# Last stage of a two-layer kernel: VectorE takes an output job one scan later, and the gate's activation moves one step

**Trace summary.** How to read it: one execution, slowest core, us unless ns; L and a number is a source line. 1 busy time by engine, 2 the same in 40 slices (tenths; PEclk the granted TensorE clock), 3 DMA queues, 4 the chain that set the end, 5 groups by cost and what they waited for, 6 DMA issues and landing times. The chain is left out here.

```text
span 1704.9 us, 41228 instructions
## 1 busy us (share of the span) xinstructions
PE 1576.8 (92%) x13088; PEld 878.9 (52%) x13088; DVE 1445.7 (85%) x3106; ACT 1193.4 (70%) x1871; POOL 1346.4 (79%) x760
## 2 busy tenths in 40 slices
PE   4879998856999999999999999999999999889988
PEld 3435654433555555555555555555555555455666
DVE  8878988995889889888998989889898898576766
ACT  6536444546888888888888888888888888634531
POOL 6676846976999998999998998998999998543545
PEclk9899999987999999999999999999999999899999
DMA  5467866788999999999999999999999999300110
GB/s 172 141 178 190 223 163 176 197 227 183 200 191 232 197 188 233 192 198 225 200 194 220 206 191 222 205 188 225 198 201 204 233 194 164 94 19 7 25 32 25
DMA packets 735176, 296.52 MB, mean 174 GB/s; under 512 B 630192, under 2 KB 697778, under 8 KB 735104
## 3 DMA queue, kind: packets, MB, share of 16 engines
q1 hardware_dynamic: 732304, 292.17, 77.3%
q0 software_dynamic: 2048, 3.15, 0.9%
q10 hardware_dynamic: 768, 0.53, 0.1%
HBM read 101.34 MB, written 58.85 MB: 94 GB/s over the span
## 5 line engine op out<-in xcount | busy, mean ns | idle before, releaser
L1297 POOL TENSOR_TENSOR probs_lo<-probs 128x1024 bf16<-128x1024 f32 x512 | 955.8, 1893 | 102.5 <-ACT probs L1247 76.1
L1247 ACT ACTIVATE probs<-scores,neg_max 128x1024 f32<-128x1024 f32 x512 | 586.9, 1147 | 162.9 <-DVE neg_max L1160 161.0
L1160 DVE CUSTOM_DVE_ANT_0 scores<-score_ps,bias_tab 128x1024 f32<-128x1024 f32 x512 | 608.0, 1221 | 45.4 <-issue 41.6
L1066 PE MATMUL score_ps<-x 128*128 128x512 bf16 x1024 | 309.7, 384 | 40.6 <-DMA x<-qk_parts 20.4
L1105 PEld LDWEIGHTS turn_ps<-ident_bf,probs 128*128 128x128 bf16 x4096 | 250.9, 98 | 61.3 <-issue 1.4
L1105 PE MATMUL turn_ps<-ident_bf,probs 128*128 128x128 bf16 x4096 | 271.4, 219 | 0.0
L1124 PE MATMUL pv_ps<-probs_t_hi,v_hi_lo 128*64 128x512 bf16 x2048 | 257.4, 383 | 0.0
L1254 ACT COPY probs_t_hi<-turn_ps 128x1024 bf16<-128x1024 bf16 x256 | 253.6, 991 | 1.2 <-PE turn_ps L1105 1.2
L1071 PE MATMUL score_ps<-x 64*128 64x512 bf16 x1024 | 208.7, 382 | 0.0
L438 POOL TENSOR_TENSOR qk_parts<-rotated,qk_parts 128x1024 bf16<-128x1024 f32 x64 | 136.5, 2136 | 69.1 <-ACT qk_parts L864 68.7
L1176 DVE COPY probs_t_hi<-turn_ps 128x1024 bf16<-128x1024 bf16 x256 | 175.4, 685 | 2.4 <-PE turn_ps L1105 2.3
(11 more groups left out here) (237 smaller groups left out, 2245.9 us busy)
## 6 DMA issues: line engine op xcount, KB each, us to landing
x<-qk_parts SPq DMA_DIRECT2D x192, 256.0 KB, 3.4
qk_parts<-qk_parts SPq DMA_DIRECT2D x252, 128.0 KB, 2.6
v_hi_lo<-v_parts SPq DMA_DIRECT2D x64, 256.0 KB, 3.2
bias_tab<-bias_by_distance SPq DMA_DIRECT2D x64, 240.0 KB, 3.9
v_parts<-bias_tab SPq DMA_DIRECT2D x52, 256.0 KB, 3.5
probs_t_lo<-probs_lo SPq DMA_TRANSPOSE x512, 3.4
v_stacked<-v_three SPq DMA_DIRECT2D x72, 32.0 KB, 2.0
g<-in_x SPq DMA_DIRECT2D x4, 512.0 KB, 6.4
```

The source lines that it names most:

```text
L1066: pe.matmul(sp_[n % 2][:, cs], QB[s][:, q], KK[s][:, cs], start=True, stop=False)
L1160: v.tensor_tensor_reduce(SB[n % 2][:], sp_[n % 2][:], TB[s][:, j:j + S], -SCALE, 3.0e38, ALU.add, ALU.min, neg_max[:, n % 16:n % 16 + 1]). ...
L1247: act.activation(PR[n % NP][:], SB[n % 2][:], ACT.Exp, bias=neg_max[:, m:m + 1], scale=-1.0, accum_out=row_sum[:, m:m + 1]).then_inc(exped, 1)
L1297: g.tensor_tensor(LQ[n % NL][:], PR[n % NP][:], PRB[n % NP], ALU.subtract).then_inc(low_made, 1)
```

**Starting point.**

| | us |
|---|---|
| median of 3 runs | 1705.5 |
| lowest, highest | 1703.99, 1708.77 |
| profiled execution, its own time | 1706.62 |
| its span | 1704.9 |
| the last stage in it (from about) | 1465 to the end |

**Reference program.**

```python
# second layer: x + s * silu(g), s from a recurrence, g from a routed network
lc   = sigmoid(tanh(xn @ cs_w1.T + cs_b1) @ cs_w2.T + cs_b2)
lam  = clip(sigmoid(decay)[None, None] * (1.0 + 0.2 * lc[..., None]), 0.0, 0.9995)
def step(state, inp):                       # over T, for each b, h
    qt, kt, vt, dt = inp
    state = state * dt[..., None] + kt[..., None] * vt[:, :, None, :]
    return state, einsum('bhe,bhef->bhf', qt, state)
s = y @ o_w.T                               # y: the outputs of the scan

top1 = argmax(softmax(xn @ gate_W.T + gate_b))
for i in range(8):                          # experts differ by a rank-4 term
    inter = relu(xn @ wi_W.T + wi_b + (xn @ lora_A[i].T) @ lora_B[i].T)
    g    += (top1 == i) * (inter @ wo_W.T + wo_b)
out = x + s * silu(g)
```

**Change tried.** VectorE no longer takes an output job in its own step: the job goes to a list and is taken in the next step, behind that step's product and scan. The other aux jobs are taken as before. The Silu of a batch is moved by one step on ScalarE, and with it the adding of the finished batch on GpSimd, which goes by the same list of steps. TensorE's order of work is the same.

```diff
-    SILU_AT = [step_of["out", 2 * b + 1, 0] + 1 for b in range(B)]
+    SILU_AT = [step_of["out", 2 * b + 1, 0] + 2 for b in range(B)]
...
             stats(1)
+            late = []
             for n in range(N):
                 scan(n)
+                for job in late:
+                    take(job)
+                late = [job for job in steps[n] if job[0] == "out"]
                 for job in steps[n]:
-                    take(job)
+                    if job not in late:
+                        take(job)
                 if n % FE == 2 and n // FE + 2 < B:
                     stats(n // FE + 2)
...
+            for job in late:
+                take(job)
             last = range(4 * (2 * B - 2), 4 * 2 * B, 4)
             v.wait_ge(gated, B)
```

**Forecast.** TensorE was taken to set the pace in the last stage. The terms -2.7 - 2.1 - 0.5 + 2.6 + 1.5 = -1.2 us led to 1704.3 us, no measurable change, range 1700.5 to 1708.5 us.

**Effect.** About level: a run takes 0.37% more time than it did.

The changed kernel takes 1714.87 us (median of 20 runs, 1702.95 to 1726.37). The kernel before, in 20 runs, takes 1709.24 us (1702.06 to 1713.77); its first three runs had a median of 1705.5. The ratio is 1.0037, with a 95% interval from 1.0021 to 1.0052: slower, by about 6 us.

A forecast was written before the change was run, and what follows sets the result against it.

The forecast's parts named there:

- the mask: Last stage, behind output job 4: TensorE's 2.77 us wait at 1648.56 for VectorE's mask should go, about -2.7 us.
- the decay: Last stage, at 1570.24: TensorE's 2.15 us wait for the decay should be cleared by the later gate, -2.1 us.
- the second gate: Last stage: second gate's Silu falls between two sigmoids, where it had been ahead of both; balance put at -0.5 us.
- the two banks: Behind outputs 0 and 1: late takes give banks back later, so TensorE's second job behind each waits, +2.6 and +1.5 us.
- TensorE sets the pace: Last stage: TensorE busy 17 to 20 of every 20 us; VectorE's 22.6 us of waits worth only TensorE's own waits.
- way to slower: GpSimd's later adding delays VectorE's scans and small operations; mask wait stays, bank waits come in full: about 1710.7 us; slower 0.07.

**Why the prediction was wrong.**

The prediction was 1704.3 us, 1.2 us less than before, with slower by over 0.3% at 0.07. The kernel became 0.37% slower (0.21 to 0.52%).

**Main cause.** The change made TensorE, the engine that sets the pace, wait more: 13.7 us in the trace of the changed kernel against 9.7 us before, counted over the last 172 to 176 us. Two things did it. First, the late take keeps one of the two PSUM banks that the small jobs share: TensorE waited 2.21 us behind output 0 and 1.16 us behind output 1. With outputs 0 and 1 alone taken in time the mean fell from 1714.72 to 1707.95 us. Second, the list of steps that delays the Silu also delays GpSimd's adding of the finished batch, which so came to run beside the router's small operations of VectorE (the router picks an expert for each token and ends in the mask). With the adding alone put back the mean fell to 1710.84 us, with both put back to 1704.72 us, 0.3% faster than the kernel before (0.12 to 0.48%).

**How much of it is the clock.** Span times mean granted clock, which takes out TensorE's stretches at half clock (0.50, 1.2 GHz), is 4.6 us higher in the changed kernel than before (standard error 0.7), and what the clock cost is 42.8 against 42.1 us, no difference. So the loss beside the kernel before is one of waits. Half clock did stand behind the 2.21 us wait in every one of the three kernels profiled with it, and at that place in none of the five without it, one trace each. What it costs on average is not shown: the kernel with the late takes alone had the wait and 13.7 us of half clock behind it in its trace, yet over its 12 runs the clock cost the same 42.1 us as before.

**The sum, term by term, from the two traces.** Forecast and measured change of TensorE's waits: the mask -2.7 and -0.5 us, the decay -2.1 and -1.8, the second gate -0.5 and +0.7, the two banks +2.6 and +2.2, +1.5 and +1.2, the waits behind the router of step 14, not in the sum, +2.6. Together -1.2 was forecast and +4.3 came.

**TensorE sets the pace, VectorE's waits are worth only what TensorE waits for them: right.** VectorE's idle time ahead of the takes fell by 22.4 us, and the kernel got slower.

**The wait for the mask goes, -2.7 us: wrong, and the step that failed.** It was 2.77 us before and 2.24 us after. The sum counted the earlier scan but gave the router's operations no added length, while the moved adding stretched them: in step 22 three lines of them (L1499, L1501 and the four of L1503) took 7.2 us together in the changed kernel, 3.2 us in the kernel before and 1.3 us with the adding put back, where the wait was gone. The prediction had this case as its way to slower, with about 1710.7 us, and gave slower a chance of 0.07, too little. The mechanism of that rival came true; its size was not worked out. Its own terms (the mask's wait stays, the others as in the sum) give +1.5 us and 1707.0, and the 3.7 us from there to 1710.7 had no term.

**The router of step 14: missing from the sum.** The same adding, one batch earlier, met the router there too: 10.8 us from its first operation to its last instead of 4.4, then 0.80 us of TensorE waiting for a transfer of stacked values, 1.35 us for the scan and 0.90 instead of 0.50 us ahead of output 3. With the adding put back the router took 6.6 us, so 4.2 us of the growth is the adding, and the rest is GpSimd's own product, which the router now met. From share 12 to share 15 (a share is TensorE's group of 16 matmuls that adds a step's product to the result, one for each of the 32 steps, counted from 0) 24.33 us passed instead of 21.67.

**The banks behind outputs 0 and 1, +2.6 and +1.5 us: mechanism right.** The waits were 2.21 and 1.16 us, a little less than forecast. The stretch behind output 0, from share 5 to share 6, grew by 3.49 us, because part of it ran at half clock; in two other kernels with the same wait, the late takes alone and the change with the adding put back, share 7 came 15.26 us behind share 6 instead of 10.15. A wait of TensorE was priced by its own length, without the clock behind it. The Trainium skill, in "TensorE: Matmul & The Clock Gate", section "HAM oscillation", says that a gap in TensorE's work can put its clock back to half for the work behind it; by that rule a wait can cost more than its length. The traces agree here: with the late takes alone the granted clock was 0.65 and then 0.50 in the two stretches of 5 us behind the 2.2 us wait. They also show that a wait's length doesn't decide it: waits of 2.69 and 2.71 us for the mask, in the kernel with the later gate and adding alone and in the kernel before with the adding alone one product later, were followed by full clock.

**The wait for the decay, -2.1 us: right, and worth more.** It fell from 2.15 to 0.35 us, and the half clock behind it in the kernel before went too: shares 9 to 11 took 4.75 us less in these two traces.

**The second gate, -0.5 us: wrong in sign.** This is the Silu of the next batch, which the change moved from ahead of two sigmoids of ScalarE to between them; the prediction gave no row for its -0.5. With the gate there, TensorE's wait for the decay ahead of output 4 grew from 0.52 to 1.32 us, while an earlier wait of 1.27 us for the first sigmoid stayed at 1.20, for there a table load of 1.28 us stands ahead of the sigmoid in both kernels. Shares 17 to 18 took 2.43 us more, part of it at half clock; that part isn't owed to the gate for certain, since the kernel with the late takes alone ran at half clock in the same place behind the short wait of 0.52 us, and the one with the later gate and adding alone did not behind 1.32 us.

**The level.** The prediction stood on a median of three runs, 1705.5 us; twenty runs of the same kernel gave 1709.24. Its range ended at 1708.5, below the kernel that it started from. That alone doesn't explain the miss: the change itself was forecast at -1.2 us and measured at +5.6.

Why the two halves do no harm one by one (late takes alone 0.9998, gate and adding alone 0.9999) is only partly shown: with late takes alone the mask came in time and paid for the bank waits, and with gate and adding alone the wait for the decay and its half clock paid for the router. In the full change the mask's gain was lost. By span times clock the halves are 0.5 and 2.5 us longer than before, 3.0 in sum, and the full change 4.6. By the mean time the full change is 5.4 us above the sum of its halves, 1.6 of it in span times clock and 3.8 in the clock's cost (error 2.1): the 3.1 us that the clock gave back with the gate and adding alone did not come in the full change, and why is open. The kernels' differences in that cost (38.6 to 44.4 us) have errors of 0.9 us and more, and how often a given wait brings half clock was seen in single traces alone: the mask's wait had half clock behind it in two of the five kernels that had it.

**What to carry to other kernels.**

When one list of steps places work on two engines, follow both: the Silu's new place was good and the adding's new place was not. Taking a result later keeps its buffer longer, so look for the first job that needs that buffer and count the wait on the pacing engine; TensorE's clock may fall behind it, which one trace can't price. Where a time can't tell two kernels apart, span times mean granted clock may: its errors here were 0.3 to 0.9 us, those of the mean time 0.5 to 1.4. Such a change is best made job by job: with two of the eight takes early again and the adding at its old place the rest of the change was 0.3% faster than no change.

**What the runs showed of the hardware.**

A VectorE operation that reads two SBUF tensors of 128x64 takes 0.23 us alone and 2.27 and 2.37 us in two places beside a GpSimd operation of 2.35 us, while the scan (PSUM and SBUF in) kept its 2.29 us in every place. The Trainium skill, in "SBUF — State Buffer", section "SBUF: two separate sides", says that VectorE with two SBUF inputs and GpSimd take turns at a shared port pair for whole instructions. By that rule the onehot operation ends with GpSimd's product, and the trace agrees: 1590.90 + 2.37 = 1593.27, the product 1590.84 + 2.35 = 1593.19. An operation with one input was held in the same way: with the late takes alone the copy of 128x256 at L1507 took 2.44 us from 1601.98, beside a product of 2.42 us from 1601.85, and 0.28 us in the changed kernel.

A single wait of 2.2 us of TensorE was followed by 3.4 us at half clock in one kernel and by 13.7 us in two others, where shares 6 to 7 went from 10.15 to 15.26 us. Two waits of 2.7 us at another place were followed by none.
